# Local attention without its masked quarter, and a residual moved by one step

### What is the reference?

```python
b, h, n, d = q.shape                        # 8 heads of 64, WINDOW = 64, QK_SCALE = 8
bq = q.reshape(b, h, w, WINDOW, d) * QK_SCALE
bk, bv = look_around(bk), look_around(bv)   # the window before and the own one
sim = jnp.einsum('bhwid,bhwjd->bhwij', bq, bk)
mask = (i < j) | (i > j + WINDOW) | (j == -1)
sim = jnp.where(mask, -jnp.finfo(sim.dtype).max, sim)
attn = jax.nn.softmax(sim, axis=-1)
out = jnp.einsum('bhwij,bhwjd->bhwid', attn, bv)
...
x = x + o @ wo
```

### What does the change do?

Scores: the 64 late queries of a head take all 128 keys, the 64 early queries 64 keys alone; two heads share the 128 partitions (64 queries each). A bank then holds 384 columns in place of 512. The maxima, the subtraction and the copies of the transposed weights become two instructions each; four biased exponentials stay four, two of them over 64 columns. The weighing is as many matmuls over 128 rows as before; the rows that were masked are zeros, written once by GpSimd at the start. VectorE's residual goes one step later, behind the sums of squares and their clamp. The transposes of the next tokens go behind those of the weights and outputs, on TensorE and ScalarE.

```diff
-                        for half in range(2):
-                            eng.matmul(ps[64 * half:64 * (half + 1), LB_S + c, :], identb[r, r], bandm[r, half, :],
+                        for a in range(2):
+                            eng.matmul(ps[W * a:W * (a + 1), LB_S + c, 0:BANKW], identb[r, r], bandm[r, :],
...
-                        mm = eng.matmul(ps[:, LB_S + c, i * 128:(i + 1) * 128], q, k,
+                        eng.matmul(ps[W * a:W * (a + 1), LB_S + c, late_cols(p)], q[:, W:2 * W], k,
+                                   start=False, stop=True, skip_group_check=True)
+                        mm = eng.matmul(ps[W * a:W * (a + 1), LB_S + c, early_cols(p)], q[:, 0:W], k[:, 0:W],
                                         start=False, stop=True, skip_group_check=True)
...
-                    for h in range(c * CH, (c + 1) * CH):
-                        mm = eng.transpose(ps[:, LB_P[c], (h % CH) * 128:(h % CH + 1) * 128],
-                                           prob[:, s % 2, h, :], ident[:, :])
+                    for p in range(CH // 2):
+                        eng.transpose(ps[:, LB_P[c], p * 128:(p + 1) * 128], prob[:, s % 2, c, late_cols(p)], ident[:, :])
+                        mm = eng.transpose(ps[0:W, LB_P[c], 256 + p * 128:256 + (p + 1) * 128],
+                                           prob[:, s % 2, c, early_cols(p)], ident[:, :])
...
-                        for w in (slice(0, 64), slice(64, 128)):
-                            mm = eng.matmul(ps[w, LB_P[c], i * (DL + 1):(i + 1) * (DL + 1)],
-                                            probT[:, c * CH + i, w], vl[:, s % VB, 2 * i + c, :], start=True, stop=True)
+                        w = slice(W * (i % 2), W * (i % 2 + 1))
+                        cols = slice(i * (DL + 1), (i + 1) * (DL + 1))
+                        eng.matmul(ps[0:W, LB_P[c], cols], probT[:, c * CH + 2 + i // 2, w],
+                                   vl[:, s % VB, 2 * i + c, :], start=True, stop=True)
+                        mm = eng.matmul(ps[W:2 * W, LB_P[c], cols], probT[:, c * CH + i // 2, w],
+                                        vl[:, s % VB, 2 * i + c, :], start=True, stop=True)
...
                 if active(L_WEIGH):
                     prob_T(1)
-                if active(L_HT):
-                    tokens_T()
-                if active(L_WEIGH):
                     prob_T(0)
                 if active(L_OUT):
                     o_T()
+                if active(L_HT):
+                    tokens_T()
...
-                    eng.activation(probT[:, c * CH:(c + 1) * CH, :].rearrange("p a b -> p (a b)"),
-                                   ps[:, LB_P[c], :], ACT.Copy).then_inc(l_ptc.sem, 1)
+                    for rows_of, at in ((slice(0, 128), 0), (slice(0, W), 2)):
+                        eng.activation(probT[rows_of, c * CH + at:c * CH + at + 2, :].rearrange("p a b -> p (a b)"),
+                                       ps[rows_of, LB_P[c], at * 128:(at + 2) * 128], ACT.Copy).then_inc(l_ptc.sem, 1)
...
-                    eng.tensor_reduce(top[:, b, 0:HL], ps[:, LB_S:LB_S + 2, :].rearrange("p c (h k) -> p (c h) k", k=128),
-                                      AX.X, ALU.max, negate=True).then_inc(l_max.sem, 1)
+                    for at, cols, n in ((0, slice(0, CH * W), 2 * W), (4, slice(CH * W, BANKW), W)):
+                        eng.tensor_reduce(top[:, b, at:at + 4].rearrange("p (c h) -> p c h", c=2),
+                                          ps[:, LB_S:LB_S + 2, cols].rearrange("p c (h k) -> p c h k", k=n),
+                                          AX.X, ALU.max, negate=True).then_inc(l_max.sem, 1)
...
                 def residual():
-                    s = t - L_OUT
+                    s = t - L_OUT - 1
...
                 if active(L_ROT):
                     squares()
                     clamp()
+                if active(L_OUT + 1):
+                    residual()
...
-                if active(L_OUT):
-                    residual()
```

More of the change, by code:

```diff
@@ L68, in build @@
     NP = NS // 2
+    W = 64
+    BANKW = CH // 2 * 3 * W
     L_AT, F_AT = [], []
@@ L96, in build @@
         shiftm = sb("shiftm", [128, 128])
-        bandm = sb("bandm", [128, 2, CH * 128], bf16)
+        bandm = sb("bandm", [128, BANKW], bf16)
         ropel = sb("ropel", [128, 4, DL])
@@ L150, in build @@
         kT = sb("kT", [128, QKB, SLABS, 128])
-        prob = sb("prob", [128, 2, HL, 128])
+        prob = sb("prob", [128, 2, 2, BANKW])
         qkT = kT[:, :, :, :].rearrange("p (b q) n t -> p b (q n t)", b=2)
@@ L166, in build @@
         probX = sb("probX", [128, 2, HX, 128])
-        probT = probX[:, 0, :, :]
+        probT = sb("probT", [128, HL, 128])
         rsum = sb("rsum", [128, HL])
@@ L189, in build @@
         setup_n, setup_w, setup_o, setup_b = S("setup_n"), S("setup_w"), S("setup_o"), S("setup_b")
+        setup_z = S("setup_z")
         setup_q, setup_u = S("setup_q"), S("setup_u")
@@ L214, in build @@
         l_qkt, l_qktc = signal("l_qkt"), signal("l_qktc")
-        l_s, l_pt, l_ptc, l_pv = (signal(n, HL // CH) for n in ("l_s", "l_pt", "l_ptc", "l_pv"))
-        l_max, l_sub, l_rsum, l_o, l_exp0 = (signal(n) for n in ("l_max", "l_sub", "l_rsum", "l_o", "l_exp0"))
+        l_s, l_pt, l_pv = (signal(n, HL // CH) for n in ("l_s", "l_pt", "l_pv"))
+        l_ptc = signal("l_ptc", 4)
+        l_max, l_sub = signal("l_max", 2), signal("l_sub", 2)
+        l_rsum, l_o, l_exp0 = (signal(n) for n in ("l_rsum", "l_o", "l_exp0"))
         l_exp1 = signal("l_exp1", CH)
@@ L239, in ht_bank, with late_cols, early_cols @@
             return BIN if g < 3 else LB_HT
+        def late_cols(p):
+            return slice(p * 2 * W, (p + 1) * 2 * W)
+        def early_cols(p):
+            return slice((CH + p) * W, (CH + p + 1) * W)
         def down_bank(p):
@@ L247, in build @@
         block = ctx.enter_context(nc.Block())
-        late = [(shiftm[:, :], ins["c_shift"]), (sq[:, 0:256], ins["c_band"]), (ropel[:, :, :], ins["c_ropel"])]
+        late = [(shiftm[:, :], ins["c_shift"]), (sq[:, 0:3 * W], ins["c_band"]), (ropel[:, :, :], ins["c_ropel"])]
         N_CONST, N_MID, N_LATE = 3, 2, len(late)
@@ L576, in scores @@
                         r, c, i = DL * (h % 2), h % 2, h // 2
+                        p, a = i // 2, i % 2
                         q = qkT[r:r + DL, b, i * 128:(i + 1) * 128]
                         k = qkT[r:r + DL, b, INNER + i * 128:INNER + (i + 1) * 128]
-                        mm = eng.matmul(ps[:, LB_S + c, i * 128:(i + 1) * 128], q, k,
+                        eng.matmul(ps[W * a:W * (a + 1), LB_S + c, late_cols(p)], q[:, W:2 * W], k,
+                                   start=False, stop=True, skip_group_check=True)
+                        mm = eng.matmul(ps[W * a:W * (a + 1), LB_S + c, early_cols(p)], q[:, 0:W], k[:, 0:W],
                                         start=False, stop=True, skip_group_check=True)
@@ L604, in weigh @@
                     g = layer * NS + s
-                    eng.wait_ge(l_ptc.sem, after(l_ptc, g, 2 - c))
+                    eng.wait_ge(l_ptc.sem, after(l_ptc, g, 2 * (2 - c)))
                     if c == 1:
@@ L815, in prepare @@
                     eng.wait_ge(late_in, 16 * N_LATE)
-                    for half in range(2):
-                        eng.activation(bandm[:, half, :].rearrange("p (a b) -> p a b", a=CH),
-                                       bc(sq[:, 128 * half:128 * (half + 1)].unsqueeze(1), [128, CH, 128]), ACT.Copy).then_inc(setup_b, 1)
+                    for cols, of, n in ((slice(0, CH * W), slice(W, 3 * W), 2 * W), (slice(CH * W, BANKW), slice(0, W), W)):
+                        eng.activation(bandm[:, cols].rearrange("p (a b) -> p a b", b=n),
+                                       bc(sq[:, of].unsqueeze(1), [128, CH // 2, n]), ACT.Copy).then_inc(setup_b, 1)
                 eng.wait_ge(w_high, layer + 1)
@@ L842, in prob_T @@
                     if layer == 0 and s == 0:
-                        eng.wait_ge(x_pv.sem, after(x_pv, NS - 1))
-                    eng.activation(probT[:, c * CH:(c + 1) * CH, :].rearrange("p a b -> p (a b)"),
-                                   ps[:, LB_P[c], :], ACT.Copy).then_inc(l_ptc.sem, 1)
+                        eng.wait_ge(setup_z, 1)
+                    for rows_of, at in ((slice(0, 128), 0), (slice(0, W), 2)):
+                        eng.activation(probT[rows_of, c * CH + at:c * CH + at + 2, :].rearrange("p a b -> p (a b)"),
+                                       ps[rows_of, LB_P[c], at * 128:(at + 2) * 128], ACT.Copy).then_inc(l_ptc.sem, 1)
                 def high_part():
@@ L890, in exps_biased @@
                     eng.wait_ge(l_pt.sem, after(l_pt, g - 2))
[L891 to L894, removed]
+                    for p in range(CH // 2):
+                        for cols, at in ((late_cols(p), 2 + p), (early_cols(p), 6 + p)):
+                            eng.activation(prob[:, b, 1, cols], ps[:, LB_S + 1, cols], ACT.Exp,
```

(12 more changed lines are left out.)

### What does the profiler show before the change?

How to read it: one execution, slowest core, us unless ns; L and a number is a source line. 1 busy time by engine, 2 the same in 40 slices (tenths; PEclk the granted TensorE clock), 3 DMA queues, 4 the chain that set the end, 5 groups by cost and what they waited for, 6 DMA issues and landing times.

```text
span 929.3 us, 29421 instructions
## 1 busy us (share of the span) xinstructions
PE 880.3 (95%) x10794; PEld 757.8 (82%) x10794; DVE 825.9 (89%) x1699; ACT 688.0 (74%) x1521; POOL 625.8 (67%) x632
## 2 busy tenths in 40 slices
PE   5999999999789999999998999798999999998998
PEld 3688788888678888888887999587888888887998
DVE  4699999996899999999997787799999999997785
ACT  2567666766578888888886666597888888887564
POOL 3576777663678777778774444776877777774563
PEclk9999999999899999999999999899999999999999
DMA  6300100000000000000000000100000000000011
GB/s 197 96 3 4 40 4 4 4 2 4 1 2 2 2 2 2 2 2 2 2 2 2 12 2 1 24 2 2 2 2 2 2 2 2 1 2 1 18 32 46
DMA packets 17869, 12.45 MB, mean 13 GB/s; under 512 B 5012, under 2 KB 16192, under 8 KB 17728
## 3 DMA queue, kind: packets, MB, share of 16 engines
q1 hardware_dynamic: 17728, 10.57, 4.0%
HBM read 8.47 MB, written 2.10 MB: 11 GB/s over the span
## 4 chain that ended last, share of the span: by engine, by line
PE 37%; POOL 25%; DVE 20%; issue 13%; ACT 2%; DVEq 1%; SPq 0%; DMA 0%; POOLq 0%; ACTq 0%
POOL rn L1495 24%; DVE ss L1193 7%; PE ps L474 6%; PE ps L718 4%; PE ps L375 4%; DVE prob L1235 4%; PE ps L419 4%; PE ps L702 2%; PE ps L704 2%; PE ps L703 2%; PE ps L365 2%; PE ps L370 2%; DVE y_all L1262 2%; DVE ssc L1201 1%; DVE rot L1217 1%
## 5 line engine op out<-in xcount | busy, mean ns | idle before, releaser
L1495 POOL TENSOR_TENSOR rn<-ssc,nhalf 128x16 f32<-128x16 f32 x64 | 241.9, 3780 | 29.1 <-DVE ssc L1201 28.8
L1486 POOL TENSOR_TENSOR t<-raw,tab 128x512 f32<-128x512 f32 x128 | 163.1, 1297 | 94.4 <-DVE rot L1217 88.9
L860 ACT ACTIVATE raw<-ps 128x1024 f32<-128x1024 f32 x64 | 65.5, 1023 | 35.5 <-PE ps L519 35.4
L1053 DVE TENSOR_REDUCE top<-ps 128x8 f32<-128x1024 f32 x64 | 78.0, 1220 | 14.3 <-PE ps L365 10.5
L517 PE MATMUL ps<-wr,hr 128*128 128x512 f32 x192 | 88.3, 460 | 0.0
L610 PEld LDWEIGHTS ps<-vl,probX 128*64 128x64 f32 x2048 | 64.9, 137 | 24.8 <-issue 20.9
L560 PE MATMUL ps<-ident,rot 128*128 128x128 f32 x512 | 68.1, 277 | 17.0 <-DVE prob L1235 7.6
L761 ACT ACTIVATE probX<-ps 128x1024 f32<-128x1024 f32 x64 | 65.9, 1029 | 24.6 <-PE ps L375 24.3
L560 PEld LDWEIGHTS ps<-ident,rot 128*128 128x128 f32 x512 | 59.4, 142 | 28.3 <-DVE rot L1217 16.9
L1217 DVE TENSOR_TENSOR rot<-t,rn 128x1024 f32<-128x1024 f32 x64 | 78.9, 1232 | 2.9 <-issue 2.9
L1209 DVE TENSOR_TENSOR t<-t 128x1024 f32<-128x1024 f32 x64 | 78.4, 1225 | 3.4 <-POOL t L1486 1.2
(11 more groups left out here) (153 smaller groups left out, 2551.2 us busy)
## 6 DMA issues: line engine op xcount, KB each, us to landing
out_dram<-x_all SPq DMA_DIRECT2D x8, 256.0 KB, 2.3
wqkv<-L_ffn_wqkv_dram SPq DMA_DIRECT2D x2, 768.0 KB, 7.1
w<-L_ffn_w_dram SPq DMA_DIRECT2D x2, 341.0 KB
x_all<-x_dram SPq DMA_DIRECT2D x1, 512.0 KB, 6.1
y_all<-ctx_dram SPq DMA_DIRECT2D x1, 512.0 KB, 7.5
wol<-L_ffn_wo_dram SPq DMA_DIRECT2D x2, 256.0 KB, 4.8
x_all<-x_dram SPq DMA_DIRECT2D x1, 256.0 KB, 3.4
y_all<-ctx_dram SPq DMA_DIRECT2D x1, 256.0 KB, 5.4
```

What stands on the lines that cost most here:

```text
L1053: eng.tensor_reduce(top[:, s % 2, 8 * half:8 * half + 8], ps[:, 2 * half:2 * half + 2, :].rearrange("p a (n k) -> p (a n) k", k=128), AX.X ...
L1486: eng.tensor_tensor(w[:, :, :, dst], r[:, :, :, src], bc(tab[:, 1:4:2, dst].unsqueeze(2), [128, 2, HL, H2]), ALU.mult)\
L1495: eng.tensor_tensor(rn[:, b, :], ssc[:, b, :], nhalf[:, :], ALU.pow).then_inc(l_rn.sem, 1)
```

### What were the times without the change?

| | before |
|---|---|
| median of 3 runs | 931.27 us |
| profiled execution, its own time | 931.19 us |
| its span | 929.3 us |
| TensorE matmul / weight load busy | 880.3 / 757.8 us (95% / 82%) |
| VectorE busy | 825.9 us (89%) |
| ScalarE busy | 688.0 us (74%) |
| GpSimd busy | 625.8 us (67%) |
| chain that ended last | PE 37%, POOL 25%, DVE 20%, issue 13% |

### What did the forecast say?

VectorE's list and the chain over GpSimd's power were taken to bound the 8.18 us step; about 0.25 us off some 60 steps is 15 us, cut to 12 for TensorE: 919 us, range 911 to 953 us.

### Faster or slower?

Run time went down by 2.4%.

The changed kernel takes 908.66 us (median of four runs, 908.21 to 909.17) against 931.14 us of the kernel before (930.99 to 931.35): a ratio of 0.9759, 95% interval 0.9742 to 0.9775, or 22.5 us less.

The account below looks back on a forecast made before the run.

Parts of the forecast that it names:

- VectorE and the chain limit the step together: Steady local attention, 8.18 us a step: VectorE busy 59.04 of 60 us, and the chain of waits through GpSimd's 3.82 us power.
- close behind: TensorE in the steady local attention: only short gaps, 0.17 us and 0.23 us, so nearly a limit too.
- The 0.23 us gap: TensorE between mask and scores: may go, since both now share one tile shape.
- the 0.17 us before the mask: TensorE's short gap in a local attention step, put down to the copy of q and k.
- The maxima save 0.2 us, the subtraction 0.05, so a step falls by 0.25: VectorE's list: maxima 1.22 to 1.0 us, subtraction 512 to 384 columns; both limits fall by about 0.25 us a step.
- The residual leaves the chain, 0.2 us: Chain between output and squares: the residual, about 0.2 us, moves under the 3.82 us power, where shorter maxima make room.
- TensorE takes back 3 of the 15 us: Scores as 16 quarter-tile matmuls, transposes of two shapes: TensorE needs slightly under 8 us, leaving 12 of 15 us.
- Some 60 steady steps make 15 us: Local attention: about 0.25 us a step over some 60 steady steps gives 15 us.
- The way to the other side: late and early scores queue on one tile, transposes of unlike width drain the array: TensorE gains 0.5 to 0.8 us and becomes the limit: step about 8.55 us, kernel about 953 us; chance of slower 0.37.

### Why was the prediction wrong?

The kernel became faster, as forecast, but by 22.5 us where 12 were forecast: 908.66 us lies under the range of 911 to 953. The main cause is that three limits of the local attention stood level at 8.18 us a step, and the change shortened all three: VectorE's list to 7.90, the chain over GpSimd's power by 0.91 us in the power and the residual besides, and TensorE's list by 0.36 us in its stretch from the mask over the scores to the next projection. Each pair of them brought 4 to 7 us of the 22.5, the chain alone less than 4 (VectorE alone and TensorE alone were not run):

| kernel | what is shorter | step | time |
|---|---|---|---|
| before | nothing | 8.18 us | 931.1 us |
| the moves of residual and token transposes alone | chain | 8.18 us | 927.6 us |
| the moves and maxima over 96 columns | chain, VectorE | 8.18 us | 927.1 us |
| these and full scores on 64x64 tiles | chain, VectorE, TensorE | 7.96 us | 913.5 us |
| the change | all three, a little more | 7.90 us | 908.7 us |
| the change with the residual put back | VectorE, TensorE | 8.11 us | 924.0 us |
| the change with 0.27 us of useless work on VectorE | chain, TensorE | 8.18 us | 924.5 us |

Point by point:

- *VectorE and the chain limit the step together.* Right, but one limit was missing. The prediction took TensorE for "close behind" because it had short gaps; with the chain and VectorE both relieved, and TensorE's work left as it was, the step stayed at 8.18 us and the chain of waits held TensorE alone. The 0.23 us gap was not spare time but part of its list: it is there in every step, and it goes when mask and scores use the same tiles. Nor is the 0.17 us before the mask shown to be a wait for the copy of q and k: with the residual put back, it was there 0.30 us after the copy had ended.
- *The maxima save 0.2 us, the subtraction 0.05, so a step falls by 0.25.* The mechanism was right and the size near: a step fell by 0.28 us, 0.28 in the maxima (1.21 to 0.93 us of VectorE's list) and 0.08 in the subtraction (0.61 to 0.53), less 0.05 that the cosines gave back (1.25 to 1.30) and some hundredths elsewhere.
- *The residual leaves the chain, 0.2 us.* Right, and too small: behind the clamp it also holds back VectorE's next work, the product with the cosines, until the power has begun, and the power then takes 2.90 us in place of 3.81. With the residual put back, it was 3.81 us again; and in the changed kernel itself the third and fourth powers of each layer, which run before the layer's first residual, still take 3.81.
- *TensorE takes back 3 of the 15 us.* This is one step that failed: it took back nothing. Its stretch from mask to projection fell from 1.43 to 1.07 us, 0.22 of the 0.36 us with the tiles of the scores alone. With 0.27 us more on VectorE the time rose by 15.8 us, so VectorE sets the step of the changed kernel.
- *Some 60 steady steps make 15 us.* This is the other step that failed: the sum has no term for the steps that are not regular. About 52 are regular, and 52 x 0.28 us is 14.6; that this is near the 15 is luck, since fewer steps and more per step cancel. But the span fell by 23.0 us, and the other 8 were not counted. Of these, 2.9 us lie in two steps of the second layer that also split the feed-forward weights (9.61 and 10.31 us before, 8.37 and 8.70 after). There the two parts of the split on VectorE fell from 1.52 and 1.86 us to 0.54 and 0.90: with no residual in front of them they start before GpSimd's second rotary product, and not behind it. With the residual put back they took 1.58 and 1.92 us again, in steps of 9.61 and 9.95; with the moves alone they took 0.51 and 0.86, in steps of 8.57 and 8.92, which is most of what that kernel gained. The last 5.5 us lie at the edges of the two layers and are not traced to a cause. TensorE's 3 us and these 8, less the few tenths between 14.6 and 15, are about the 10.5 us between forecast and gain.
- *The way to the other side: late and early scores queue on one tile, transposes of unlike width drain the array.* Neither cost anything. From the first weight load of the scores to the projection, the 32 loads on quarter tiles take 1.04 us (304.01 to 305.05), where 16 took 1.09 (307.00 to 308.09); the transposes of 128 and of 64 columns follow each other every 0.11 us, eight of them in 0.88 us, where the eight of one width take 0.90 in the kernel with the moves alone.

The profile page's chain of waits still names the power for 19% of the span of the changed kernel. It is a path through the work, not proof that a shorter power would help: it has 0.97 us of slack in a regular step. How far TensorE stands behind VectorE now is not shown by a run. An estimate is 8.18 less the 0.36 us of its stretch, 7.82 us, so 0.08 us behind; for the kernel with full scores on quarter tiles, where TensorE is the limit, the same sum is 8.18 - 0.22 = 7.96 us, as measured.

### What carries over to other kernels?

When several engines are busy for nearly all of a step, take each one's list as a limit of its own, its small regular gaps included, and ask of a change what it does to every one of them: one that shortens a single list may give nothing. Look at which instruction the engines start side by side at the head of the longest wait; putting an independent short one between can be worth more than its own time. Count the irregular steps apart from the regular ones.

### What did the runs show of the hardware?

The power of 128x16 elements took 3.81 us when VectorE's cosines (two SBUF operands, 1.22 us) had begun 0.17 us before it, and 2.90 us when it began ahead of them; the cosines then took 1.26 us. The same held the other way round: the first part of the split of the feed-forward weights on VectorE, with one SBUF operand, took 1.52 us where a rotary product of GpSimd had just begun, and 0.54 us where, by the 1.29 us that one product takes, it began just ahead of the second, while the pair of products took 2.80 us in place of 2.53. Its second part, with two SBUF operands, took 1.86 us and 0.90. Timeline of the kernel before, VectorE and then GpSimd:

```profile
631.78 1.52 DVE L1299 TENSOR_SCALAR whi<-w 128x682 int32<-128x682 int32 x1
...
641.75 1.86 DVE L1303 TENSOR_TENSOR w1r<-w,whi 128x682 fp32r<-128x682 f32 x1
```

```profile
630.40 2.53 POOL L1486 TENSOR_TENSOR t<-raw,tab 128x512 f32<-128x512 f32 x2 [1.49 <-DVE rot L1217]
```

and of the changed kernel:

```profile
619.62 0.54 DVE L1321 TENSOR_SCALAR whi<-w 128x682 int32<-128x682 int32 x1
...
627.95 0.90 DVE L1325 TENSOR_TENSOR w1r<-w,whi 128x682 fp32r<-128x682 f32 x1
```

```profile
618.50 2.80 POOL L1509 TENSOR_TENSOR t<-raw,tab 128x512 f32<-128x512 f32 x2 [2.35 <-DVE rot L1235]
```

The Trainium skill, SBUF — State Buffer, Who interferes with whom, says that VectorE and GpSimd share a pair of ports as an exclusive lock, that an elementwise operation of VectorE with two inputs in SBUF contends with GpSimd's reads, and that the order of issue decides who waits. The times of the power, of the cosines and of the second part of the split agree; the first part has one input in SBUF, and is no case of what is cited here. That the lock is the reason was not isolated by a run of its own.
